# Attention and FFN block on eight cores: output scaled by 1/sum through DRAM rows, query sums spread by ScalarE, weight rounding on GpSimd, inputs laid out by partition

## What was changed

- The probabilities are no longer multiplied by 1/sum before the transposes (except for the last pair). Instead 1/sum (128 rows x 4 tiles) is transposed by TensorE to 4 rows of 128, copied out of PSUM by ScalarE, written to DRAM, and read back with one copy for each partition; VectorE multiplies the output of the weighted values by it, in place of ScalarE's copy.
- The sums of squares of the queries, which four small operations spread over the partitions of the two heads, are spread by ScalarE in place of VectorE; the order of q_scale is changed to suit.
- The subtraction that ends the rounding of an FFN weight goes from VectorE to GpSimd; the exponent passes read the upper 16 bits and write bf16.
- The host lays out every input by partition. Identity and first key weights are one transfer, and so are mask, rope tables and norm weights.
- At the start layer norm goes by halves, VectorE does both copies of x and the cosine tables (GpSimd did them all), and the first two query units are plain float32 matmuls on unsplit operands.
- The separate body for t from 12 on is gone, and the orders within the body are new on each engine.

```diff
+            def write_inverse(n):
+                if not 0 <= n < NP - 1:
+                    return
+                sp.wait_ge(inv_copied, n + 1)
+                if n >= 2:
+                    sp.wait_ge(inv_in[n % 2], 16 * (n // 2))
+                sp.dma_start(scratch_inv[n % 2], inv_rows[0:NB, n % 2]).then_inc(inv_out[n % 2], 16)
+            def read_inverse(n):
+                if not 0 <= n < NP - 1:
+                    return
+                sp.wait_ge(inv_out[n % 2], 16 * (n // 2 + 1))
+                if n >= 2:
+                    sp.wait_ge(oT_done, n - 1)
+                rows = scratch_inv.rearrange("b i p -> b (i p)")[n % 2:n % 2 + 1]
+                sp.dma_start(inv_all[:, n % 2], rows.broadcast_to([P, NB * P])).then_inc(inv_in[n % 2], 16)
...
+                sp.dma_start(x_sb[:, 2 * j:2 * j + 2].rearrange("p j c -> p (j c)"), x[:, 2 * j * C:(2 * j + 2) * C]).then_inc(x_in[j], 16)
+            sp.dma_start(first_sb[:], first).then_inc(first_in, 16)
             load_wq(0)
-            load_tables(0, cos_k, sin_k, 0, NB)
-            for a, row in ((0, q_w), (1, k_w)):
-                sp.dma_start(norm_w[:, a], row.rearrange("(o d) -> o d", o=1).broadcast_to([P, D])).then_inc(norms_in, 16)
-            load_tables(1, cos_q, sin_q, NB, RT)
-            sp.dma_start(wv_sb[:], wv_rows).then_inc(wv_in, 16)
-            sp.dma_start(wk_sb[:, :, D:W4], wk_rows[:, :, D:W4]).then_inc(wk_in[1], 16)
+            sp.dma_start(const_sb[:, S - P:], consts).then_inc(consts_in, 16)
+            sp.dma_start(wv_sb[:].rearrange("p c n -> p (c n)"), wv).then_inc(wv_in, 16)
+            sp.dma_start(wk_sb[:].rearrange("p c n -> p (c n)"), wk).then_inc(wk_in, 16)
             load_wq(1)
-            sp.dma_start(maskf[:, S - P:S], mask).then_inc(mask_in, 16)
+            load_wq(2)
+            load_wo(0)
             for i in range(WFR):
                 load_wf(i)
-            load_wo(0)
-            load_wq(2)
-            load_own()
             load_wo(1)
             load_wq(3)
-            for t in range(-1, LAST):
-                if t % 2 == 0 and 3 <= t // 2 + 4 < NQ:
-                    load_wq(t // 2 + 4)
+            sp.dma_start(y_sb[:].rearrange("p c n -> p (c n)"), own).then_inc(own_in, 16)
+            write_inverse(0)
+            read_inverse(0)
+            load_wq(4)
+            for t in range(1, LAST):
+                write_inverse(t)
+                read_inverse(t)
+                if t % 2 == 1 and (t + 9) // 2 < NQ:
+                    load_wq((t + 9) // 2)
...
+                if u >= RT:
                     pe.wait_ge(q_rope, u if u > 4 else u - 1)
+                    if c == 0:
+                        pe.wait_ge(wq_lo_done, CC * q)
+                    if q == 1:
+                        pe.wait_ge(xq_lo_done, c + 1)
+                else:
+                    pe.wait_ge(xq_done, c + 1)
+                    if u == 0:
+                        pe.wait_ge(wq_in[0], 16)
+                    for k in range(CC):
+                        mm = pe.matmul(q_bank(u)[:], xq[:, k, c * P:(c + 1) * P], wq_raw[:, 0, k], start=(k == 0), stop=(k == CC - 1))
+                    mm.then_inc(q_ready, 1)
+                    return
...
+            def inverse_rows(n):
+                if not 0 <= n < NP - 1:
+                    return
+                pe.wait_ge(inv_done, n + 1)
+                if n > 0:
+                    pe.wait_ge(pT_lo_done[0], n)
+                else:
+                    pe.wait_ge(k_copied, KV)
+                pe.transpose(bank_t[0][0:NB, 0:P], inv_sum[:, n % 2], idf).then_inc(inv_ready, 1)
...
                 scores(t + 1, 3)
+                q_transposes(t + 3)
                 transposes(t, 3)
+                inverse_rows(t)
+                scores(t + 1, 0)
                 scores(t + 1, 2)
-                scores(t + 1, 0)
+                weighted_values(t - 1)
+                transposes(t, 0)
+                scores(t + 1, 1)
                 transposes(t, 2)
-                transposes(t, 0)
-                q_transposes(t + 3)
-                weighted_values(t - 1)
-                scores(t + 1, 1)
                 transposes(t, 1)
                 q_proj(t + 5)
                 part(middle.get(t))
                 out_proj(t - 1)
                 part(end.get(t))
-            def late_body(t):
-                scores(t + 1, 3)
-                transposes(t, 3)
-                transposes(t, 2)
-                scores(t + 1, 2)
-                transposes(t, 0)
-                q_transposes(t + 3)
-                scores(t + 1, 0)
-                weighted_values(t - 1)
-                part(middle.get(t))
-                part(end.get(t))
-                scores(t + 1, 1)
-                transposes(t, 1)
-                out_proj(t - 1)
...
-            def q_mean_square(u):
-                if not 0 <= u < NU:
-                    return
-                dve.wait_ge(q_sq, u + 1)
-                if u >= 2:
-                    dve.wait_ge(q_pow, u - 1)
-                for h in range(2):
-                    for a in range(2):
-                        src = q_sumsq[a * R0:(a + 1) * R0, u % 2].rearrange("p (j h) -> p j h", h=2)[:, :, h]
-                        i = dve.tensor_scalar(q_meansq[h * R0:(h + 1) * R0, u % 2, 2 * a:2 * a + 2], src, RMS_EPS * D, None, ALU.add)
-                i.then_inc(q_ms, 1)
...
-            def inverse(n, tiles):
+            def inverse(n):
                 if not 0 <= n < NP:
                     return
-                for i in range(tiles.start, tiles.stop):
+                for i in range(NB):
                     dve.wait_ge(exp_done[i], n + 1)
-                dve.reciprocal(inv_sum[:, n % 2, tiles], row_sum[:, n % 2, tiles]).then_inc(inv_done, 1)
+                if 2 <= n < NP - 1:
+                    dve.wait_ge(inv_ready, n - 1)
+                dve.reciprocal(inv_sum[:, n % 2], row_sum[:, n % 2]).then_inc(inv_done, 1)
+            def last_normalise(i):
+                dve.wait_ge(inv_done, NP)
+                p = probs[:, (NP - 1) % 2, tri(i)]
+                dve.tensor_scalar(p, p, inv_sum[:, (NP - 1) % 2, i:i + 1], None, ALU.mult).then_inc(probs_ready[i], 1)
+            def oT_scale(n):
+                if not 0 <= n < NP:
+                    return
+                dve.wait_ge(out_ready, n + 1)
+                if n >= 2:
+                    dve.wait_ge(wo_done, n - 1)
+                dst = oT[:, n % 2].rearrange("p h (i r) -> p h i r", r=R0)
+                src = bank_o[:].rearrange("p (i h r) -> p h i r", h=2, r=R0)
                 if n == NP - 1:
-                    dve.wait_ge(inv_done, 2 * n + (1 if tiles.start >= 2 else 2))
-                    for i in reversed(range(tiles.start, tiles.stop)):
-                        p = probs[:, n % 2, tri(i)]
-                        dve.tensor_scalar(p, p, inv_sum[:, n % 2, i:i + 1], None, ALU.mult).then_inc(probs_ready[i], 1)
+                    dve.tensor_copy(dst, src).then_inc(oT_done, 1)
+                else:
+                    dve.wait_ge(inv_in[n % 2], 16 * (n // 2 + 1))
+                    inv = inv_all[:, n % 2].rearrange("p (i h r) -> p h i r", h=2, r=R0)
+                    dve.tensor_tensor(dst, src, inv, ALU.mult).then_inc(oT_done, 1)
...
-                dve.tensor_scalar(wf_pow[:, i % 2].bitcast(U32), wf_raw[:, i % WFR].bitcast(U32), 0x7F800000, None,
-                                  ALU.bitwise_and).then_inc(wf_chain, 1)
+                upper = wf_raw[:, i % WFR].bitcast(U16).rearrange("p (n b) -> p n b", b=2)[:, :, 1]
+                dve.tensor_scalar(wf_pow[:, i % 2].bitcast(U16), upper, 0x7F80, 0x0040, ALU.bitwise_and,
+                                  ALU.bitwise_or).then_inc(wf_chain, 1)
             def wf_magic(i):
                 dve.wait_ge(wf_chain, 2 * i + 1)
-                dve.tensor_scalar(wf_pow[:, i % 2], wf_pow[:, i % 2], E4M3_MIN_NORMAL, 1.5 * 2.0 ** 20, ALU.max,
+                dve.tensor_scalar(wf_pow[:, i % 2], wf_pow[:, i % 2], 1.5 * E4M3_MIN_NORMAL, 2.0 ** 20, ALU.max,
                                   ALU.mult).then_inc(wf_chain, 1)
-            def wf_round(i):
-                dve.wait_ge(wf_sum, i + 1)
-                dve.tensor_tensor(wf_target(i), wf_raw[:, i % WFR], wf_pow[:, i % 2], ALU.subtract).then_inc(wf_done, 1)
...
+            x_copy(0)
+            x_copy(1)
             norm_weights()
-            x_copy(1)
-            xq_low(0)
-            xq_low(1)
+            cos_table(norm_w[:, 0], ck, 0, NB)
+            cos_table(norms[:, 0], cq, NB, RT)
...
+                if t < NP - 1:
+                    inverse(t)
                 masked_min(t + 1, 3)
+                q_rotate(t + 4)
                 pT_low(t, 3)
                 masked_min(t + 1, 2)
-                q_rotate(t + 4)
+                oT_scale(t - 1)
                 q_low(t + 3)
-                pT_low(t, 2)
-                inverse(t + 1, slice(2, 4))
+                if t - 1 in keys_at:
```

(111 more changed lines are left out.)

412 lines of the change are left out of this document (160 added, 252 removed).

## The program it belongs to

```python
xn = layernorm(x)                                    # x: (4, 512, 256)
# attention: 32 query heads, 4 key/value heads, head size 128
q, k, v = xn @ Wq, xn @ Wk, xn @ Wv                   # Wq 256x4096, Wk and Wv 256x512
q, k = rope(rms_norm(q) * q_w), rope(rms_norm(k) * k_w)
scores = causal(q @ k.T / sqrt(128))                  # 8 query heads share one key head
attn = softmax(scores) @ v
a = attn.reshape(b, s, 4096) @ Wo                     # Wo 4096x256
# FFN: operands rounded to fp8 (e4m3), hidden size 1024, outputs bf16
g, u = e4m3(xn) @ e4m3(w_gating[0]), e4m3(xn) @ e4m3(w_gating[1])
f = e4m3(gelu(g) * u) @ e4m3(w_linear)
out = x + a + f
```

## Where the time went without the edit

| what | before |
|---|---|
| median of 3 runs | 208.53 us (208.41 to 209.44) |
| profiled execution, span of the slowest core | 207.4 us (eight cores: 202.6 to 207.4) |
| TensorE (PE) busy | 175.4 us, 85% |
| VectorE (DVE) busy | 176.4 us, 85% |
| ScalarE (ACT) busy | 130.3 us, 63% |
| GpSimd (POOL) busy | 132.1 us, 64% |
| ScalarE's copies of the outputs of the weighted values (L1065) | 10.6 us |
| issue to landing of a transfer, median | 3.1 us (x_sb) to 13.8 us (wk_sb) |
| moved by DMA | 14.51 MB in 11731 packets |
| mean granted TensorE clock | 0.948 of full speed on the slowest core |
| chain that ended last | DVE 50%, PE 26%, issue 11%, DMA 6%, ACT 4% |

### Its profile

How to read it: one execution, slowest core, us unless ns; L and a number is a source line. 1 busy time by engine, 2 the same in 40 slices (tenths; PEclk the granted TensorE clock), 3 DMA queues, 4 the chain that set the end, 5 groups by cost and what they waited for, 6 DMA issues and landing times.

```text
span 207.4 us, 3758 instructions; the slowest of 8 cores (202.6 to 207.4 us)
## 1 busy us (share of the span) xinstructions
PE 175.4 (85%) x1013; PEld 148.0 (71%) x1013; DVE 176.4 (85%) x487; ACT 130.3 (63%) x499; POOL 132.1 (64%) x148
## 2 busy tenths in 40 slices
PE   6435999984999979998988799988997779699993
PEld 2235888982887868887876688876987568569872
DVE  3407985779999999999999999998999998998562
ACT  2122866786787758686947396775878456457820
POOL 0146895557977988676979886786577844740300
PEclk9965899999699999999999999999999978969998
DMA  5669983300020033103410401130020001200001
GB/s 141 166 128 229 295 222 116 101 0 3 2 101 2 2 104 135 67 3 101 155 51 3 152 0 51 31 127 25 26 95 9 0 0 32 71 5 0 0 0 51
DMA packets 11731, 14.51 MB, mean 70 GB/s; under 512 B 704, under 2 KB 8384, under 8 KB 11712
## 3 DMA queue, kind: packets, MB, share of 16 engines
q1 hardware_dynamic: 11712, 14.29, 23.3%
HBM read 14.02 MB, written 0.26 MB: 69 GB/s over the span
## 4 chain that ended last, share of the span: by engine, by line
DVE 50%; PE 26%; issue 11%; DMA 6%; ACT 4%; SPq 2%; DVEq 1%; ACTq 0%
DVE probs L755 9%; DVE q_meansq L727 8%; PE bank_y L494 6%; DVE pT_lo L778 6%; DMA norm_w<-in_k_w 6%; DVE wg L795 5%; DVE rope_a L660 4%; DVE rope_b L663 3%; DVE wf_pow L785 3%; PE bank_t L457 2%; DVE q_lo L738 2%; PE bank_o L324 1%; PE bank_o L323 1%; PE bank_o L322 1%; PE bank_q L322 1%
## 5 line engine op out<-in xcount | busy, mean ns | idle before, releaser
L1038 ACT ACTIVATE probs<-probs,exp_bias 128x512 f32<-128x512 f32 (+2 forms) x64 | 36.0, 565 | 27.7 <-DVE exp_bias L755 27.5
L1251 POOL TENSOR_SCALAR probs<-probs,inv_sum 128x512 f32<-128x512 f32 (+3 forms) x60 | 36.3, 612 | 25.3 <-DVE inv_sum L764 25.3
L755 DVE CUSTOM_DVE_ANT_0 probs<-bank_s,maskf,q_scale 128x512 f32<-128x512 f32 (+2 forms) x64 | 33.6, 539 | 5.2 <-PE bank_s L324 4.7
L457 PE MATMUL bank_t<-idf,probs 128*128 128x128 f32 x160 | 27.9, 281 | 10.0 <-POOL probs L1251 8.6
L494 PE MATMUL bank_y<-wo_sb,oT 128*128 128x256 f32 x128 | 32.2, 397 | 1.0 <-ACT oT L1065 1.0
L778 DVE TENSOR_TENSOR pT_lo<-bank_t,pT_hi 128x384 fp32r<-128x384 f32 (+1 forms) x64 | 28.5, 448 | 3.3 <-ACT pT_hi L1052 3.3
L457 PEld LDWEIGHTS bank_t<-idf,probs 128*128 128x128 f32 x160 | 19.4, 143 | 16.4 <-POOL probs L1251 12.2
L494 PEld LDWEIGHTS bank_y<-wo_sb,oT 128*128 128x128 f32 x128 | 24.5, 198 | 5.3 <-issue 1.9
L1244 POOL TENSOR_TENSOR rope_a<-rope_a,rope_b 128x512 f32<-128x512 f32 x16 | 20.6, 1288 | 9.3 <-DVE rope_b L663 9.3
L1052 ACT ACTIVATE pT_hi<-bank_t 128x384 fp32r<-128x384 f32 (+1 forms) x64 | 25.1, 417 | 1.1 <-PE bank_t L457 1.1
L1199 POOL TENSOR_TENSOR wq_lo<-wq_raw,wq_hi 128x512 fp32r<-128x512 f32 x16 | 20.5, 1286 | 6.0 <-ACT wq_hi L959 6.0
(11 more groups left out here) (130 smaller groups left out, 439.0 us busy)
## 6 DMA issues: line engine op xcount, KB each, us to landing
wq_raw<-in_wq SPq DMA_DIRECT2D x8, 512.0 KB, 3.8
wo_sb<-in_wo SPq DMA_DIRECT2D x8, 512.0 KB, 3.5
wf_raw<-in_w_gating SPq DMA_DIRECT2D x8, 256.0 KB, 7.4
wf_raw<-in_w_linear SPq DMA_DIRECT2D x4, 256.0 KB, 2.8
x_sb<-in_x SPq DMA_DIRECT2D x2, 256.0 KB, 3.1
wv_sb<-in_wv SPq DMA_DIRECT2D x1, 512.0 KB, 12.5
wk_sb<-in_wk SPq DMA_DIRECT2D x1, 384.0 KB, 13.8
y_sb<-in_x SPq DMA_DIRECT2D x2, 128.0 KB, 8.8
```

The lines of the kernel that those rows point to most:

```text
L457: mm = pe.transpose(bank_t[i % 2][:, to:to + P], probs[:, n % 2, first:first + P], idf[:])
L755: dve.tensor_tensor_reduce(probs[:, r, tri(i)], bank_s[i % 2][:, part_of_bank(i)], maskf[:, S - w:S], scale=q_scale[:, q % 3, i // 2, s:s ...
L1038: act.activation(p, p, ACT.Exp, bias=exp_bias[:, n % 2, i:i + 1], scale=-1.0, accum_out=row_sum[:, n % 2, i:i + 1]).then_inc(exp_done[i], 1)
L1251: pool.tensor_scalar(p, p, inv_sum[:, n % 2, i:i + 1], 1.0, ALU.mult, ALU.mult).then_inc(probs_ready[i], 1)
```

## Measured

The kernel now needs 6.6% more time.

| what | before | after |
|---|---|---|
| median | 208.99 us (208.41 to 211.66, 4 runs) | 222.71 us (222.57 to 223.25, 4 runs) |
| ratio, 95% interval | | 1.066 (1.061 to 1.070), slower |
| profiled execution, span of the slowest core | 207.4 us | 220.8 us (core 1) |
| TensorE / VectorE busy on it | 175.4 / 176.4 us | 194.7 / 158.6 us |
| ScalarE / GpSimd busy on it | 130.3 / 132.1 us | 136.3 / 104.2 us |

The change made the kernel slower by 13.7 us. Two things happened at once, and the list of cores of the changed kernel separates them: span, and mean granted TensorE clock as a share of full speed.

What follows compares the result with a forecast made beforehand. VectorE was taken to bound the kernel, with TensorE's order the limit once it was relieved; start -5 and -2.5, TensorE idle time -7 and end -1 us gave 208.5 - 15.5 = 193 us, range 186 to 200.

Steps and rivals of the forecast that it cites:

- The start: Up to the first pairs: -5 us from a shorter wait for norm weights, -2.5 us from small sums leaving the chain.
- the earlier norm weights: At the start: the wait for norm weights, landing at 16.5 us, shrinks through larger loads not behind x copies; -5 us.
- the small sums out of the chain: In the chain around 26.6 us: small sums of up to 1.23 us each leave VectorE; -2.5 us.
- VectorE's relief: Over the whole kernel: VectorE's 176 us of work end near 140, against TensorE's 175.
- The exponent passes: On VectorE: passes of 735 ns work on half as many bytes; all 24 together lose 7 us.
- The idle time of TensorE that was to be won: From 36 to 160 us: TensorE idle 3.6 + 9.1 us, somewhat over half won back; -7 us.
- The end: At the end of the kernel: -1 us.
- ScalarE: Loses 10.6 us of copies, gets tiny spreads and row copies of perhaps 17 us; can hold them, 73 of 100 busy.
- The rival that was named: DRAM round trip of inverse sums stalls VectorE 1 to 2 us in 15 steps; about 213 us; slower by over 0.5%: 0.05.

## Afterwards

### Why the prediction was wrong

It forecast 193 us (186 to 200) with 0.92 for faster; the kernel took 222.7 us in place of 209.0.

**The main cause: the new orders within the engines cost more than the relief of VectorE brought, above all in the last steps (+12.7 us), and a lower TensorE clock comes on top (about +7 us).** At full clock, on one core of each kernel, the start won 7.6 us, the middle (head pairs 2 to 12) lost 3.1, and the rest to the end took 64.4 us in place of 51.7. The low clock adds about 7 us: in the changed kernel the median core took 213.1 us at full clock and 220.5 at 0.81. The kernel before had no such core in the profiled execution.

**The start: right, and the size near.** The prediction gave -5 us for the earlier norm weights and -2.5 us for the small sums out of the chain. The constants landed at 11.5 us in place of 16.5, and pair 2 began 7.6 us earlier. How the 7.6 us divide between the two was not measured.

**VectorE's relief: right in kind, half in size.** It forecast 176 to about 140 us; it came to 158.6. The exponent passes were to lose 7 us and took 2 more (19.2 us in place of 17.1), and that is half of the gap. It is not the bytes: with GpSimd idle beside it the first pass takes 0.42 us, about what its shortest took before (0.40), and the second 0.29 us, where it took 0.43 in the kernel before. But six of the twelve second passes stand beside the subtraction that the change moved to GpSimd, and take 1.13 us. The first takes up to 1.30 us beside GpSimd's weight work. Some 4 us more come from operations that the change did not touch: the products of the key rotation take 775 ns in place of 506 and the mask of the activation chunk 710 in place of 383. The one key product that the timeline of core 1 lists by itself took 1.38 us, beside GpSimd's addition for the weights; the mask is in these rows, from core 2 of the changed kernel, first with GpSimd at its rounding, then with it idle:

```profile
165.76 1.33 POOL L1248 TENSOR_TENSOR wl<-wf_raw,wf_pow 128x512 bf16<-128x512 f32 x1
166.11 1.13 DVE L838 TENSOR_SCALAR act_magic<-act_b 128x512 uint16<-128x512 uint16 x1
...
190.98 0.29 DVE L838 TENSOR_SCALAR act_magic<-act_b 128x512 uint16<-128x512 uint16 x1
```

The Trainium skill, page "SBUF — State Buffer", section "SBUF: two separate sides", says that some forms of VectorE's instructions and GpSimd's share one pair of ports, held as an exclusive lock for the whole instruction. The trace agrees in kind: 1.13 us against 0.29 us for the same operation, and in the rows above VectorE's operation ends 0.15 us behind GpSimd's (167.24 and 167.09 us).

**The idle time of TensorE that was to be won: this step failed.** The prediction took 7 us back between 36 and 160 us, on the ground that TensorE's order would be the limit once VectorE was free. TensorE was busy 91 of 100 us before and 90 after, at full clock, while VectorE fell from 98 to 83. The steps without extra work took 8.8 to 9.5 us from pair to pair before and 9.1 to 9.9 after. The steps with extra work on VectorE are longer: a key group made two steps of 10.1 to 10.8 us before, and the last two make one of 11.5 us each after; TensorE stands meanwhile, because its next instruction waits for something that VectorE has behind that work. What held the middle was ScalarE's order: with ScalarE copying the high part of this pair before the exp of the next, as the kernel before did, cores at full clock were 4.6 us faster (212.6 to 208.0), VectorE's wait for that copy fell from 18.3 to 2.0 us, and the middle took 96.1 and 97.4 us, against 101.0 and 101.4 with the change and 98.0 before it. So even with this put right the middle gains 0.5 to 1.9 us and not 7. Two more runs priced the ties of TensorE to VectorE. With the reciprocal moved ahead of the extra work, cores at full clock were 3.3 us faster, all of it from pair 12 on. With the whole path of 1/sum left out they were 6.9 us faster, 206.2 us, and still behind the 204.9 us of the kernel before.

**The end: -1 us forecast, +12.7 us measured from pair 12 on.** The -1 us was put down without a row or a reason, and the order there was not looked at: this step failed by the most. The diff drops the separate late body, moves the FFN parts one step later, and puts the scaling of the output on VectorE ahead of the last activation chunk. Of the 12.7 us, 10.5 lie behind the start of pair 15. FFN parts back in their old steps, in a kernel with an idle gap added at the start, took 2.3 to 3 us from this stretch, by two cores' traces at the low clock, and gave 1.3 back before it. With the last activation chunk then put ahead of the last copy as well, and nothing else, that kernel was 4.8 us faster (222.95 against 227.73 us, all cores at the low clock in both). The chunk's place is the largest single item of the end that was isolated. The reciprocal's place has 3 us (64.4 and 66.3 us from pair 12 on became 61.4 and 63.0). What is left, some 3 us, is the remainder of these prices, which were taken in different kernels and at different clocks; it may lie in the dropped late orders, which were not put back by themselves.

**ScalarE: the sum right, the order without a term.** It was to lose 10.6 us and get perhaps 17; it went from 130.3 to 136.3 us. Its sum did no harm; its order cost the 4.6 us above.

**The clock: not in the prediction at all.** The granted clock of the kernel before was 1.00 from 60 to 160 us on its slowest core; the changed kernel has 0.81 there, a level between full speed (2.4 GHz) and half of it (1.2 GHz). With TensorE busy 96 of 100 us at that level little of VectorE's relief can show. The same level goes with only 2 to 3 us more in the kernel before (204.6 against 207.2 us, median cores, on a chip where it had both), in which VectorE is busy 98 of 100 us. So in this case the kernel whose limit had moved to TensorE felt TensorE's clock more. What brings the level on is settled in part. An idle gap of 6 us at the start left it on 0 of 16 pairs on one chip, where two variants without the gap (the reciprocal moved, the path of 1/sum left out) had it on 15 of 24 and 18 of 36, and on 4 of 16 on another, where the change itself had 14 of 16. On a further chip two kernels with the gap, the FFN parts moved, had it on all pairs. So on two chips the low clock went with a start without a gap; what in the start does it, whether it does so by itself, and why chips differ, is open.

The Trainium skill, page "TensorE: Matmul & The Clock Gate", section "Seeing it yourself", names a third state of 13/16 of 2.4 GHz, set by a peak-current limit when cores of a die run dense matmuls together, and says that all-zero operands don't trip it. The level agrees with the 0.81 of the traces. What it says of zeros is not tested here: a start filled with matmuls on zeros brought the level to none of 40 pairs, but the same kernel without them had it on none of 52. The page has the whole die fall; here pairs of cores fell one by one, cores 0 and 1 at 0.831 beside cores 2 and 3 at 0.966 and 0.942, and the measurement decides. That it needs several cores at work was not tested, as every run used all eight.

**The rival that was named did not happen.** A time of 213 us was given to the round trip of 1/sum through DRAM. No wait of VectorE for that read is in the trace of the changed kernel; the read landed 4.8 to 7.2 us after its issue on the slowest core. The path did cost 6 to 7 us, and half of it is the place of the reciprocal ahead of it. That the time came out above 213 us does not speak for this rival.

### What to carry to other kernels

When the busiest engine is relieved, ask what the next engine's instruction waits for in each kind of step; engines with a fixed order lose time at the steps with extra work, and an operation that gates another engine belongs ahead of that work. Read the last few steps by themselves, since there nothing overlaps: one operation ahead of another was worth 4.8 us of 223. And look at the granted clock of every core before a gain is put on TensorE: the changed kernel, which fills TensorE more, ran at the lower clock more often here, and paid 7 us for it where the kernel before paid 2 to 3.

### What the runs showed of the hardware that was not expected

- A granted clock of 0.81 that held from about 17 us for some 160 us, by pairs of cores. Its share of the pairs depends on the kernel and the chip: 9 of 16 and 14 of 16 for the changed kernel, 1 of 28 and 6 of 28 for the kernel before on two chips, 0 of 52 on another.
- Keeping the clock at full speed through the start of the kernel before, with 32 matmuls on zeros, was worth nothing: 209.05 against 209.11 us.
- A pause of 3.4 us near the end had a second price: the granted clock was 0.50 behind it, and eight matmuls took 3.45 us in place of 1.97.
- The means of the exponent passes on VectorE hide two cases. The pass that reads only the upper 16 bits of each 32-bit word took 0.42 us with GpSimd idle, no less than the shortest pass on whole words (0.40 us). The next one, on bf16 in place of float32, took 0.29 us in place of 0.43 with GpSimd idle, and 1.13 us beside GpSimd's subtraction.
- An operation of VectorE that takes 0.29 us alone ended 0.15 us behind the GpSimd operation that it had overlapped, 1.13 us after its own start.
